# Causal attention on one core: the first score pass also multiplies the keys that the mask leaves out

**Trace summary.** How to read it: one execution, slowest core, us unless ns; L and a number is a source line. 1 busy time by engine, 2 the same in 40 slices (tenths; PEclk the granted TensorE clock), 3 DMA queues, 4 the chain that set the end, 5 groups by cost and what they waited for, 6 DMA issues and landing times. The chain is left out here.

```text
span 7778.4 us, 129509 instructions
## 1 busy us (share of the span) xinstructions
PE 6449.0 (83%) x43200; PEld 3719.6 (48%) x43200; DVE 5193.6 (67%) x11773; ACT 3732.1 (48%) x9544; POOL 3194.1 (41%) x3308
## 2 busy tenths in 40 slices
PE   7997678788789978887888885999996888878887
PEld 4554344444345545555456652233332555546654
DVE  4555677777645557776577755777765777567775
ACT  2222456555522225555266632666664555446662
POOL 0001244434400007776188832221123777348870
PEclk9999677777789999999999997998888999999999
DMA  1000212112000000000011112221220000101111
GB/s 37 1 1 4 54 37 54 37 39 52 19 15 1 1 24 21 22 20 22 21 24 24 23 25 49 54 48 43 54 54 32 22 22 21 24 20 23 24 23 43
DMA packets 166592, 220.02 MB, mean 28 GB/s; under 512 B 83055, under 2 KB 127802, under 8 KB 160698
## 3 DMA queue, kind: packets, MB, share of 16 engines
q1 hardware_dynamic: 164026, 210.17, 11.4%
q10 hardware_dynamic: 1920, 1.57, 0.1%
HBM read 96.87 MB, written 37.75 MB: 17 GB/s over the span
## 5 line engine op out<-in xcount | busy, mean ns | idle before, releaser
L1037 ACT ACTIVATE loc_probs_s<-loc_s,loc_tops 128x128 f32<-128x128 f32 x2048 | 735.6, 369 | 582.7 <-DVE loc_tops L928 577.4
L801 POOL TENSOR_TENSOR loc_rn<-loc_ss,common_minus_half 128x16 f32<-128x16 f32 x256 | 747.8, 2921 | 242.3 <-DVE loc_ss L882 242.3
L1598 DVE TENSOR_REDUCE rotary_tops<-rotary_a 128x1 f32<-128x512 f32 x1024 | 655.0, 685 | 270.1 <-PE rotary_a L1888 269.2
L1598 DVE TENSOR_REDUCE causal_tops<-causal_a 128x1 f32<-128x128 f32 (+3 forms) x1024 | 469.4, 487 | 345.0 <-PE causal_a L1891 342.9
L821 POOL TENSOR_TENSOR loc_probs_s<-loc_probs_s,loc_rs 128x512 f32<-128x512 f32 x512 | 533.1, 1041 | 317.8 <-DVE loc_rs L932 317.8
L1751 ACT ACTIVATE rotary_pT<-rotary_b 128x512 f32<-128x512 f32 x1024 | 546.4, 603 | 207.0 <-PE rotary_b L1918 206.4
L320 ACT ACTIVATE moe_sg<-moe_g 128x512 f32<-128x512 f32 x448 | 267.6, 597 | 753.1 <-PE moe_u L366 752.7
L260 DVE TENSOR_TENSOR moe_h<-moe_sg,moe_u 128x512 f32<-128x512 f32 x448 | 304.9, 686 | 432.7 <-ACT moe_sg L320 432.7
L123 POOL TENSOR_TENSOR moe_norm_rstd<-moe_norm_veps,common_minus_half 128x4 f32<-128x4 f32 x32 | 32.3, 1009 | 1300.0 <-DVE moe_norm_veps L106 1300.0
L1156 PE MATMUL loc_s<-loc_kT,loc_qT 128*64 128x256 f32 x4096 | 548.5, 391 | 0.0
L364 PE MATMUL moe_g<-moe_hTs,stage_wup 128*128 128x512 f32 (+1 forms) x896 | 485.0, 623 | 38.1 <-DVE moe_h L260 37.9
(11 more groups left out here) (263 smaller groups left out, 15865.7 us busy)
## 6 DMA issues: line engine op xcount, KB each, us to landing
loc_v_early<-loc_vs SPq DMA_DIRECT2D x448, 128.0 KB, 2.3
causal_q_rows<-causal_q_held SPq DMA_DIRECT2D x48, 384.0 KB
causal_k_rows<-causal_k_held SPq DMA_DIRECT2D x48, 384.0 KB
rotary_q_rows<-rotary_q_held SPq DMA_DIRECT2D x48, 384.0 KB
rotary_k_rows<-rotary_k_held SPq DMA_DIRECT2D x48, 384.0 KB
causal_k_held<-causal_parts SPq DMA_DIRECT2D x80, 128.0 KB, 2.9
rotary_k_held<-rotary_parts SPq DMA_DIRECT2D x80, 128.0 KB, 3.8
ffn_shifted<-stage_Y SPq DMA_DIRECT2D x64, 128.0 KB
```

Of the source, the lines that this page charges most:

```text
L801: pl.tensor_tensor(rn[:, t, :], ss[:, :], W["minus_half"][:, 0:2 * LH], ALU.pow)\
L1037: act.activation(probs[:, k % 4, j, :], s_bank[k % 2][:, j * BAND:(j + 1) * BAND], ACT.Exp, bias=top[:, k, j:j + 1], accum_out=sums[:, k, ...
L1598: v.tensor_reduce(tops[:, par, b, h:h + 1], a_bank[a % 3][:, 0:keys], AX.X, ALU.max, negate=True).then_inc(self.top.sem, 1)
```

**Timings so far.**

| | us |
|---|---|
| the profiled execution, its own time | 7780.45 |
| its span | 7778.4 |
| TensorE matmul busy (PE) | 6449.0 (83%) |
| VectorE busy (DVE) | 5193.6 (67%) |
| ScalarE busy (ACT) | 3732.1 (48%) |
| GpSimd busy (POOL) | 3194.1 (41%) |
| first-pass score matmuls (L1888), causal, x1024 | 354.8 |
| VectorE maxima of them (L1598), causal, x1024 | 469.4, idle before them 345.0 |

**Reference program.**

```python
attn = jnp.einsum('bhqd,bhkd->bhqk', q, k) * scale
causal = jnp.tril(jnp.ones((t, t), dtype=bool))
attn = jnp.where(causal, attn, -jnp.inf)
# _custom_softmax(attn):
a = jnp.clip(a, -100.0, 100.0)
m = jnp.max(a, axis=-1, keepdims=True)
e = jnp.exp(a - m)
p = e / (jnp.sum(e, axis=-1, keepdims=True) + 1e-06)
p = p + 1e-08
attn = p / jnp.sum(p, axis=-1, keepdims=True)
out = jnp.einsum('bhqk,bhkd->bhqd', attn, v)
```

**Change tried.** Ahead of each first-pass score matmul of blocks 0, 1 and 2, TensorE multiplies the same queries with the keys behind the block, 384, 256 or 128 columns, into the rest of the bank. Nothing reads these columns: `top` takes its maximum over the first `keys` columns. Block 3 (all 512 keys) and the rotary stage are as before. `mul` is a matmul with start and stop set.

```diff
                     keys = P * (b + 1) if causal else SEQ
+                    if keys < SEQ:
+                        mul(bank[:, keys:SEQ], rep["q"][0:PAIR_ROWS, par, h, b * P:(b + 1) * P],
+                            rep["k"][0:PAIR_ROWS, par, h, keys:SEQ])
                     ins = pe.matmul(bank[:, 0:keys], rep["q"][0:PAIR_ROWS, par, h, b * P:(b + 1) * P],
                                     rep["k"][0:PAIR_ROWS, par, h, 0:keys], start=True, stop=not causal)
```

**Predicted.** The prediction took no engine to be full in the causal stage, with TensorE setting the pace at half clock. 7770 + 65 (unhidden filling) - 100 (higher clock) = 7735 us, range 7650 to 7840.

**Effect.** Run time stayed within half a per cent, up by 0.45%.

The change made the kernel slower: 7808.12 us (median of 5 runs, 7803.1 to 7815.31) against 7772.59 us before in the same comparison, ratio 1.0045 with a 95% interval of 1.0031 to 1.006, or about 35 us. The forecast was 7735 us, faster.

What follows compares the result with a forecast made beforehand.

Steps and rivals of the forecast that it cites:

- That no engine is full, and that TensorE sets the pace after the clock has fallen: Causal stage: TensorE busy 1044 of 1299 us, VectorE 944; after gaps, TensorE works without one at half rate.
- The added columns, 3072 per group, about 2 us of TensorE: Causal stage, 64 groups: blocks 0 and 1 filled mostly at half clock, about 2 us per group, 130 us in all.
- Half of them hidden, which left +65 us: Causal stage: an estimated half of the 130 us of filling falls into gaps of TensorE, leaving +65 us.
- The clock, up to -100 us for a rise from 0.77 to 0.85: Causal stage: busier TensorE cuts the half-clock share from 46% to 30%, worth up to 100 us of its time.
- The reading that the rotary stage holds 0.91 because it multiplies all keys: Rotary stage, all keys multiplied: clock 0.91, TensorE busy 887 of 970 us; cited for the causal stage's hoped-for rise.
- The strongest way to the other side: Causal stage: wide blocks, nothing added there, cause the drops; clock stays 0.77, filling costs 65 us or more, 7835; slower 0.37.

**Why the prediction was wrong.**

A slot here is the time of two first-pass scores; a group of four heads has eight, two for each block of queries, and the causal stage has 64 groups.

**The main cause of the outcome.** The filling of blocks 1 and 2 falls into slots in which TensorE already works almost without a gap, those of block 1 mostly at half clock, and there the columns are added to the path. With blocks 1 and 2 alone filled the kernel took 1.0051 of the time before (1.0031 to 1.0071), about 40 us; with block 0 alone filled, the same number of columns, 1.0004 (0.9992 to 1.0016). The whole change took 1.0045, 35 us.

**That no engine is full, and that TensorE sets the pace after the clock has fallen: right.** Per group of four heads TensorE is idle for 1.11 us in the last slot of block 3, 1.59 and 1.12 in the two of block 0, the clock falls in or behind these gaps, and the two slots of block 1 run with 0.00 and 0.02 us of idle, 3.5 of their 4.3 us at 1.2 GHz. The forecast saw that order of events and put TensorE's gap down to VectorE, which reads the wide blocks meanwhile. This holds for three groups of four. The 4 us that it was read from (1440 to 1444 us) are in the fourth kind, where a sequence starts: there TensorE waited 2.90 us for the DMA of the keys, and in the next gap that it named (1448 to 1452 us) 2.18 us for GpSimd. The 4 us behind it, which it put wholly at half rate, had a granted clock of 0.65. What the forecast didn't carry over to the filling is the rest of it: it was seen that block 1 runs at half clock because TensorE is behind there, and yet its filling was put down as half hidden.

**The added columns, 3072 per group, about 2 us of TensorE: right in size.** Before the change 59% of the scores of block 0, 89% of block 1 and 4% of block 2 started at 1.2 GHz; after it, 46% to 48%, 77% to 78% and 7%. With 0.16, 0.107 and 0.053 us for 384, 256 and 128 columns at 2.4 GHz and twice as much at 1.2, the latter shares give 0.93 + 0.76 + 0.22 = 1.9 us. That it is the columns and not the instructions was not argued in the forecast; one matmul over all 512 keys, with no instruction more than before, took 1.0036 (1.0024 to 1.0048). The Trainium skill, "TensorE: Matmul & The Clock Gate", section "Step-by-step: what each phase is for", says that a matmul's throughput is a matter of the number of columns alone; this run and the spacing of 0.21 us behind 256 columns and 0.11 us behind 128 at half clock agree.

**Half of them hidden, which left +65 us: wrong as a flat share.** Of the 120 us that 1.9 us per group make, a third went into idle time that the trace shows: TensorE's idle time went from 4.01 to 3.37 us per group, 0.64 less. It is not a share of all columns but depends on the slot. The 1408 columns in the two slots of block 0 made them 0.07 us shorter together; the 512 in the first slot of block 1 made it 0.29 us longer. The gaps that shrank most are the wait for GpSimd's parts of the maxima in the second slot of block 0 (1.06 to 0.71 us per group) and the wait for VectorE in the first (1.59 to 1.47).

**The clock, up to -100 us for a rise from 0.77 to 0.85: this step failed, and it turned the sign.** In its place the runs showed less rise and no gain in time from a higher clock that added columns buy. First, the rise was less than half as large, 0.77 to 0.80. Time at half clock fell by 1.0 us per group (9.26 to 8.27), which can save TensorE 0.5 us at most, 32 us over 64 groups. With 1.9 added, 0.64 in gaps and up to 0.5 given back by the clock, 0.8 us or more would remain; 0.46 was measured. The rest isn't resolved (ends of matmuls are modelled, so short gaps don't show as idle). Second, even a clock of nearly 0.85 doesn't by itself bring the time. With 1536 columns put into the wait for GpSimd's parts instead, the granted clock was 0.84, nearly the value that was hoped for, and the time was 1.0000 of before (0.9988 to 1.0012): what TensorE gained there went into the columns that bought the clock, and into a new wait of 0.76 us in a later slot. That doesn't make the clock worthless: between executions of one and the same kernel it goes with the time. Of 30 of the kernel before, the two with the highest clock over the whole execution (0.912) took 7765.7 and 7769.7 us, the two with the lowest (0.906) 7800.0 and 7806.0; which of the two drives the other isn't shown. The reading that the rotary stage holds 0.91 because it multiplies all keys was drawn from two stages that differ in much else, and no run bore it out: with all keys multiplied, the causal stage came to 0.80.

**The strongest way to the other side was the right mechanism in the main, with too high a price.** It said that the clock falls because of the wide blocks, where TensorE waits for VectorE and where nothing is added. In 52 groups before the change the clock fell 52 times, and the longest gap of TensorE close ahead of the fall, or around it, was 39 times the wait for VectorE to clip a second-pass bank, in the first slot of block 0, and 13 times the wait for a new sequence's keys by DMA. Both gaps are still there after the change (1.47 us per group in the first slot of block 0, 1.59 before; 1.03 and 1.11 in the last of block 3), and they are still the gap concerned in 40 of 50 falls. Columns are in fact added in these two slots, 768 and 384 per group, yet the gaps shrank by only 0.12 and 0.08 us. The Trainium skill, "TensorE: Matmul & The Clock Gate", section "A second HAM failure mode: psum-queue depth-cycling", describes a clock that goes back and forth because TensorE keeps pausing between groups of matmuls while it goes round through PSUM banks; this trace agrees for the 39 falls at the wait for VectorE to free a bank, and not for the 13 at the wait for a DMA. The price given was 65 us, to 7835; measured were 35, and the clock did rise a little (0.77 to 0.80).

**What stays open.** The filling stands ahead of the score it belongs to, so it also delays that score. Filling behind it wasn't tried, since TensorE would then write a bank that VectorE is reading. Why the clock comes back later with only blocks 1 and 2 filled (0.74) isn't explained; the runs show only that it does. And the profiled executions with block 0 filled and with the columns in the wait were the fastest of their kernel (7764.67 and 7767.35, medians 7790.50 and 7785.52), that with only blocks 1 and 2 filled was one of the longer ones (7839.28, median 7825.03), so what each change costs is read from the ratios and not from these spans.

**What to carry to other kernels.**

Before adding work to an engine, cut the stage into the slots of its schedule and look at the engine's idle time in each: here, what was added in the slots where it is idle for over a microsecond cost nothing that could be measured, what was added where it is idle for 0.0 was paid for, and one share for the whole stage (1044 of 1299 us busy, 80%) says neither. Look also at what each gap waits for and on which side of the wait the added work stands: one stretch read as typical can be the exception. If extra matmuls are to keep TensorE's clock up, try them in its gaps; even there the clock has to be worth something: ask what TensorE would wait for next if it were faster.

**What the runs showed of the hardware.**

TensorE's granted clock did not follow its work in a simple way. The same number of added columns changed the clock of the causal stage by +0.04 (in the slots that have gaps, block 0), by -0.03 (in slots without gaps, blocks 1 and 2) or by +0.07 (in the wait for GpSimd), from 0.77. Each figure is of one profiled execution; the medians of the clock over the whole execution, over 9 to 30 runs each, go the same way: 0.908 before, 0.9135 with block 0 filled, 0.905 with blocks 1 and 2, 0.9205 with the columns in the wait. So added columns raised the clock where they took the place of idle time; where TensorE was already busy without a gap they made the stretches at half clock longer: from 9.3 us in the mean (52 stretches between 950 and 2000 us) to 11.1 (49). The clock fell at long gaps of TensorE whatever they waited for, a bank that VectorE frees or a DMA.
